# Expert rows combined and normalised inside the dense sums that read them

**Trace summary.** One profiled execution on the slowest core, in us unless ns is written; L12 is line 12 of the kernel. 1 busy time (PEld: TensorE's weight loads), 2 busy tenths in 40 slices (PEclk: granted clock), 3 DMA queues, 4 the chain that ended last, 5 costly groups with the idle time before them and its releaser, 6 DMA issues. The chain is left out here.

```text
span 6657.1 us, 91573 instructions
## 1 busy us (share of the span) xinstructions
PE 5195.0 (78%) x22747; PEld 3550.6 (53%) x22748; DVE 3514.9 (53%) x7704; ACT 2499.8 (38%) x5918; POOL 1679.7 (25%) x1614
## 2 busy tenths in 40 slices
PE   6939998999796999998999497674756666326886
PEld 3516664444584777766788375463334444213476
DVE  9837777778553444443000334324489999664111
ACT  7947774666230000002223000232456565311343
POOL 5877770000011000001111300144334444010012
PEclk9979998999798999998999799786767777668888
DMA  1113333333363222220356421365234444310055
GB/s 30 23 20 99 102 101 111 151 150 152 114 198 90 70 71 70 73 63 30 112 188 197 131 71 38 102 198 164 68 95 134 135 134 135 84 47 2 26 153 170
DMA packets 407368, 682.81 MB, mean 103 GB/s; under 512 B 72610, under 2 KB 304813, under 8 KB 406573
## 3 DMA queue, kind: packets, MB, share of 16 engines
q1 hardware_dynamic: 328684, 490.20, 22.9%
q0 software_dynamic: 74016, 186.25, 10.3%
q10 hardware_dynamic: 4512, 4.46, 0.2%
HBM read 511.42 MB, written 169.02 MB: 102 GB/s over the span
## 5 line engine op out<-in xcount | busy, mean ns | idle before, releaser
L1784 POOL DMA_INDIRECT e_xb<-table,source x188 | 180.7, 961 | 2383.7 <-issue 1925.1
L1099 DVE TENSOR_TENSOR a_diff<-a_cu 128x640 f32<-128x640 uint16 x480 | 396.2, 825 | 628.0 <-PE a_pa L1137 628.0
L995 PE MATMUL ty_pc<-ty_ohr,ty_ohl 128*128 128x512 bf16 (+1 forms) x3416 | 661.2, 357 | 2.5 <-DVE ty_ohl L934 2.5
L2629 POOL DMA_INDIRECT mx_at_rows<-heads,mx_at_ix x416 | 483.6, 1162 | 617.4 <-PE mx_at_pa L2675 514.6
L1137 PE MATMUL a_pa<-a_diff,y_sb 128*128 128x320 f32 (+1 forms) x2000 | 549.0, 435 | 63.4 <-DVE a_diff L1106 63.4
L1762 DVE TENSOR_TENSOR e_ys<-e_py,e_bl 128x256 f32<-128x256 f32 x188 | 79.9, 425 | 970.4 <-PE e_py L1711 970.4
L1741 ACT ACTIVATE e_h<-e_phid,e_b 128x256 f32<-128x256 f32 (+1 forms) x760 | 333.1, 438 | 689.0 <-PE e_phid L1699 671.6
L969 ACT CAST ty_new<-ty_pc 128x512 uint16<-128x512 f32 x854 | 449.8, 542 | 265.2 <-PE ty_pc L995 265.2
L1699 PE MATMUL e_phid<-e_xt,e_w 128*128 128x256 f32 (+1 forms) x2800 | 526.2, 346 | 2.9 <-ACT e_xt L1729 2.9
L1711 PE MATMUL e_py<-e_wl,e_h 128*128 128x256 f32 x2288 | 512.4, 379 | 0.0
L995 PEld LDWEIGHTS ty_pc<-ty_ohr,ty_ohl 128*128 128x128 bf16 x3416 | 314.0, 98 | 349.8 <-DVE ty_ohl L934 4.2
(11 more groups left out here) (611 smaller groups left out, 8992.4 us busy)
## 6 DMA issues: line engine op xcount, KB each, us to landing
counts<-ty_snap SPq DMA_DIRECT2D x122, 800.0 KB, 3.3
a_cu<-counts SPq DMA_DIRECT2D x500, 160.0 KB, 2.2
mx_work<-bc SPq DMA_DIRECT2D x160, 320.0 KB, 3.6
e_w<-in_L_ffn_W SPq DMA_DIRECT2D x33, 1024.0 KB
e_wl<-in_L_ffn_W SPq DMA_DIRECT2D x32, 1024.0 KB, 7.9
e_wl<-in_L_ffn_Wd SPq DMA_DIRECT2D x32, 1024.0 KB, 5.7
ybuf<-e_ys POOLq DMA_DIRECT2D x78, 256.0 KB
e_w<-in_L_ffn_w SPq DMA_DIRECT2D x16, 1024.0 KB
```

Source lines behind the costliest of these rows:

```text
L995: mm = pe.matmul(pc[:, q, 0:w], ohl[:, h, j, ts(q, P)], ohr[:, h, j, 0:w], start=j == 0, stop=j == ROWS - 1)
L1099: v.tensor_tensor(diff[:, m % DIFFS, :], cu[:, s % R, :], cu[:, (s - 1) % R, :], ALU.subtract).then_inc(done, 1)
L2629: g.indirect_dma_start(self.rows[:, h * STEP + j, :], None, self.table, bass.IndirectOffsetOnAxis(ap=self.ix[:, h, j:j + 1], axis=0)).then ...
```

**Timings so far.**

| | us |
|---|---|
| median of 3 runs | 6660.32 |
| lowest, highest | 6659.06, 6661.24 |
| the profiled execution's own time | 6658.88 |
| its span | 6657.1 |
| TensorE busy in the span | 5195.0 (78%) |
| VectorE busy | 3514.9 (53%) |
| ScalarE busy | 2499.8 (38%) |
| GpSimd busy | 1679.7 (25%) |
| mean granted TensorE clock | 0.877 of full speed |

**Reference program.**

```python
x = x + _L0_ffn_ref(_layernorm(x, axis=-1)[None], ...)[0]
x = x + _L1_gnn_ref(_layernorm(x, axis=-1), edge_index, L1_gnn_W, L1_gnn_b)
x = x + _L1_ffn_ref(_layernorm(x, axis=-1)[None], ...)[0]
x = x + _L2_gnn_ref(_layernorm(x, axis=-1), edge_index, L2_gnn_W, L2_gnn_b, L2_gnn_gamma, L2_gnn_beta)
```

**Change tried.** The phases c1 and c3 are gone, and `dense_layers` takes a `Gathered` source, the scale and a destination. GpSimd's gathers run within the phase of the sums. In the first pass, VectorE combines and normalises five tiles (function `level`) right ahead of the subtracts of steps 0, 5, 10, 15 and 20, with the operations of c1 and c3 and groups of 5 throughout. TensorE waits at each step of that pass for the count `leveled` of its tile. ScalarE first issues the loads of the weights, then takes the five square roots. The wait for the weights on VectorE moves to the start of the second pass. a2 writes the rows to `k.y`, a4 to a buffer `xs` of its own in SBUF; the stores to `table` and the loads from it are gone. The class `Gathered` is moved up in the file and unchanged.

```diff
 class Gathered:
...
-def dense_layers(nc, name, k, counts, layers, table=None):
+def dense_layers(nc, name, k, counts, layers, source, scale, dest, eps=1e-5):
...
-    parts = ((0, 1), (1, 5), (5, 15), (15, NT))
...
-        xld = ph.sems("xld", len(parts), "hardware") if table is not None else None
-        diffed, looped, multiplied, summed, taken, transformed, freed, scaled, passed = (
-            ph.sem(n) for n in ("diffed", "looped", "multiplied", "summed", "taken", "transformed", "freed", "scaled", "passed"))
+        source.begin(nc, k, ph)
+        chain, measured, varied, root, leveled = (ph.sem(n) for n in ("chain", "measured", "varied", "root", "leveled"))
+        st = ph.sb("st", [P, NT, 6])
+        mean, var, dif, rstd = (ph.sb(n, [P, NT]) for n in ("mean", "var", "dif", "rstd"))
+        diffed, looped, multiplied, summed, taken, transformed, freed, scaled, advanced = (
+            ph.sem(n) for n in ("diffed", "looped", "multiplied", "summed", "taken", "transformed", "freed", "scaled", "advanced"))
...
-        xs = [ph.sb("xs", [P, NT, D]) if table is not None else k.y]
+        xs = [ph.sb("xs", [P, NT, D]) if dest is None else dest]
...
-                if table is not None:
-                    for (t, n), s in zip(parts, xld):
-                        a.dma_start(xs[0][:, t:n, :], table[t * P:n * P, :].rearrange("(t p) d -> p t d", p=P)).then_inc(s, 16)
                 for i, l in enumerate(turned):
                     _, w, bias = layers[l]
                     a.dma_start(wsb[:, i, :, :], w.rearrange("(k p) n -> p k n", p=P)).then_inc(wld, 16)
                     a.dma_start(bb[:, i, :], bias.partition_broadcast(P)).then_inc(wld, 16)
+                for g in range(NG):
+                    a.wait_ge(varied, g + 1)
+                    a.activation(rstd[:, ts(g, G)], var[:, ts(g, G)], ACT.Sqrt).then_inc(root, 1)
...
-                for s in xld or ():
-                    a.wait_ge(s, 16)
+
+            @b.gpsimd
+            def _(g):
+                source.fetch(g)
 
             @b.vector
             def _(v):
+                c = Chain(v, chain)
                 v.sem_inc(diffed, R)
+
+                def level(g):
+                    tiles, s = range(g * G, g * G + G), ts(g, G)
+                    source.update(v, tiles)
+                    for t in tiles:
+                        v.wait_ge(source.added, t + 1)
+                        v.bn_stats(st[:, t, :], k.x[:, t, :]).then_inc(measured, 1)
+                    v.wait_ge(measured, tiles[-1] + 1)
+                    c(v.tensor_tensor(mean[:, s], st[:, s, 1], st[:, s, 4], ALU.add))
+                    c(v.tensor_scalar(mean[:, s], mean[:, s], 0.5, None, ALU.mult))
+                    c(v.tensor_tensor(dif[:, s], st[:, s, 1], st[:, s, 4], ALU.subtract))
+                    c(v.tensor_tensor(dif[:, s], dif[:, s], dif[:, s], ALU.mult))
+                    c(v.tensor_scalar(dif[:, s], dif[:, s], 0.25, eps, ALU.mult, ALU.add))
+                    c(v.tensor_tensor(var[:, s], st[:, s, 2], st[:, s, 5], ALU.add))
+                    c(v.scalar_tensor_tensor(var[:, s], var[:, s], 1.0 / D, dif[:, s], ALU.mult, ALU.add))
+                    v.sem_inc(varied, 1)
+                    v.wait_ge(root, g + 1)
+                    c(v.reciprocal(rstd[:, s], rstd[:, s]))
+                    c(v.tensor_tensor(rstd[:, s], rstd[:, s], scale[:, s], ALU.mult))
+                    for t in tiles:
+                        v.tensor_scalar(xs[0][:, t, :], k.x[:, t, :], mean[:, t:t + 1], rstd[:, t:t + 1], ALU.subtract, ALU.mult).then_inc(leveled, 1)
...
-                v.wait_ge(wld, 32 * len(turned))
                 loops = 0
                 for n, s, m in steps():
+                    if n == 0 and s % G == 0:
+                        level(s // G)
+                    if n == 1 and s == 0:
+                        v.wait_ge(wld, 32 * len(turned))
                     v.wait_ge(near[s % R], 16 * (m // R + 1))
...
-                    if l == 0 and p == 0 and xld and s in [t for t, _ in parts]:
-                        pe.wait_ge(xld[[t for t, _ in parts].index(s)], 16)
+                    if n == 0:
+                        pe.wait_ge(leveled, s + 1)
                     if l and p == 0:
...
-        refresh(nc, "c1", k, Gathered(ybuf[0:16 * BLOCK, :], 1), scale=k.dinv, keep=True)
-        dense_layers(nc, "a2", k, counts, [("next", a["L1_gnn_W"][0], a["L1_gnn_b"][0]), ("next", a["L1_gnn_W"][1], a["L1_gnn_b"][1]), ("sums", None, None)])
+        dense_layers(nc, "a2", k, counts, [("next", a["L1_gnn_W"][0], a["L1_gnn_b"][0]), ("next", a["L1_gnn_W"][1], a["L1_gnn_b"][1]), ("sums", None, None)],
+                     Gathered(ybuf[0:16 * BLOCK, :], 1), k.dinv, k.y)
...
-        refresh(nc, "c3", k, Gathered(ybuf[0:nb * BLOCK, :], 2), scale=k.dinv, table=table)
-
-        dense_layers(nc, "a4", k, counts, [("keep", a["L2_gnn_WT"], a["L2_gnn_b"])], table)
+        dense_layers(nc, "a4", k, counts, [("keep", a["L2_gnn_WT"], a["L2_gnn_b"])], Gathered(ybuf[0:nb * BLOCK, :], 2), k.dinv, None)
```

More of the change, by code:

```diff
@@ L1002, in _, with __init__, begin, fetch @@
                     add(rounds, u)
-def dense_layers(nc, name, k, counts, layers, table=None):
+class Gathered:
+    RING = 16
+    def __init__(self, ybuf, choices):
+        self.ybuf, self.choices = ybuf, choices
+    def begin(self, nc, k, ph):
+        self.k = k
+        self.landed = [RowDma(nc, n, 16 * self.choices * len(range(n, NT, self.RING))) for n in range(self.RING)]
+        self.once, self.added, self.passed = ph.sem("once"), ph.sem("added"), ph.sem("passed")
+        self.rows = ph.sb("rows", [P, self.RING, self.choices, D])
+    def fetch(self, g):
+        back = self.k.back
+        for t in range(NT):
+            if t >= self.RING:
+                g.wait_ge(self.added, t - self.RING + 1)
+                g.sem_inc(self.passed, 1)
+            for q in range(self.choices):
+                g.indirect_dma_start(self.rows[:, t % self.RING, q, :], None, self.ybuf,
+                                     bass.IndirectOffsetOnAxis(ap=back[:, q * NT + t:q * NT + t + 1], axis=0)).then_inc(self.landed[t % self.RING].sem, 16)
+    def update(self, v, tiles):
+        x, coef = self.k.x, self.k.coef
+        for q in range(self.choices):
+            last = q == self.choices - 1
+            for t in tiles:
+                if q == 0:
+                    self.landed[t % self.RING].wait(v, 16 * self.choices * (t // self.RING + 1))
+                else:
+                    v.wait_ge(self.once, t + 1)
+                v.scalar_tensor_tensor(x[:, t, :], self.rows[:, t % self.RING, q, :], coef[:, q * NT + t:q * NT + t + 1], x[:, t, :],
+                                       ALU.mult, ALU.add).then_inc(self.added if last else self.once, 1)
+def dense_layers(nc, name, k, counts, layers, source, scale, dest, eps=1e-5):
     W, R, DIFFS, EARLY, LATE = NP // NG, 5, 4, 3, 8
     H, TILES, BANKS = W // 2, G, 2 * KD
-    parts = ((0, 1), (1, 5), (5, 15), (15, NT))
     PASSES = len(layers) * NG
@@ L1046, in _ @@
                             sp.wait_ge(diffed, (l * NG + p) * NT + s + 2)
-                            sp.sem_inc(passed, 1)
+                            sp.sem_inc(advanced, 1)
                             sp.dma_start(cu[:, s % R, :], counts[ds(slots[s % R] * P, P), ds(p * W, W)]).then_inc(near[s % R], 16)
@@ L1850, in update @@
             v.scalar_tensor_tensor(x[:, t, :], self.tmp[:, t % G, :], 0.0, x[:, t, :], ALU.max, ALU.add).then_inc(self.added, 1)
[L1853 to L1890, removed]
 def refresh(nc, name, k, source, scale=None, table=None, keep=False, dest=None, gate=None, spill=None, eps=1e-5):
```

**Effect.** Change in run time: -1.2%.

| | before | after |
|---|---|---|
| median, us | 6660.78 (4 runs) | 6577.12 (4 runs) |
| lowest, highest | 6659.06, 6665.13 | 6574.34, 6586.86 |
| ratio, 95% interval | | 0.9876 (0.9859 to 0.9893) |
| profiled execution | 6658.88 | 6586.86 |

A forecast was written before the change was run, and what follows sets the result against it. At each seam TensorE idles behind a chain of GpSimd and VectorE, which could overlap its sums. 35.2 (a2) + 52.4 (a4) - 2.4 (late counts) = 85.2 us off 6658.9 is 6573.7; the median stands 1.4 higher: 6575, range 6564 to 6590.

The forecast's parts named there:

- a2's start: In a2, TensorE starts when the first group of rows ends, at 2067.3 and not 2106.44: 39.1 us earlier.
- the shared queues: In each seam, loads of counts and weights share DMA queues with the first gathers: nothing taken, 1 us at worst.
- a2's waits: In a2's first pass, TensorE idles 0.9 us, then three times 1.0, waiting for VectorE's groups: 3.9 us.
- a4's start: In a4, TensorE starts at 3734.3 and not at 3803.68: 69.4 us earlier.
- a4's waits: In a4's first pass, TensorE idles 3.1 us, then three times 3.2, waiting for VectorE's groups: 12.7 us.
- the clock's: In a4's first pass, TensorE's clock halves behind waits: half of three groups (2.6) and 1.7 in the last, 4.3 us.
- Late counts: In both first passes, the fifth step's counts arrive about when wanted: 0.3 us for each of eight groups, 2.4 us.
- Rival (A): In a4, each gather meeting a subtract waits for it: 6 to 7 us more, 6582; chance 0.12.
- (B): Counts late by 2 us in each of eight groups, if gathers crowd the queues: 6589; chance 0.05.
- (C): TensorE's clock stays half all first pass: a4 alone 6607, chance 0.04; both stages 6654, chance 0.02.
- (D): Slower than before: slow gathers set the pace, passing 85 us from one each 2.8; 6708 at 3.5; chance 0.02.

The follow-up runs named there:

- late: Changed kernel, with SP asking for first counts only after three added tiles and ScalarE loading weights after the second group's root; 6575.7 us.
- fill: Changed kernel, plus four unused TensorE matmuls ahead of steps 5, 10, 15 and 20 in a4's first pass; 6579.6 us.
- drain_fill: As fill, and in the first passes each subtract must end before VectorE issues the next; 6575.0 us.
- ring8: Changed kernel with 8 buffers of differences instead of 4, so VectorE may be 8 steps ahead; 6578.6 us.
- best2: ring8 with weights loaded as in late, a2's first counts asked for as in late, and scaled rows made by ScalarE as in act_rows; 6562.3 us.
- act_rows: Changed kernel with ScalarE making the five scaled rows of a group instead of VectorE, which adds one small operation; 6564.8 us.
- drain: Changed kernel with only a wait between subtracts of the first passes, each ending before the next is issued; 6580.0 us.
- after_again: The changed kernel run and profiled once more, with nothing altered; 6574.2 us, ratio to before 0.9868.
- a4_alone: Kernel before with only the second seam joined (c3 into a4), c1 and a2 left as before; 6610.0 us, ratio 0.9913.

**Why the prediction was right, and where its terms were not.**

- **a2's start.** Forecast 39.1 us. TensorE started 16.8 us after the first gather (2069.93 - 2053.15), where 14.9 was counted: 1.9 short. The step that failed is the one that took nothing for the shared queues and gave it 1 us at worst; late showed what it was.
- **a2's waits.** Forecast 0.9 and three of 1.0; measured 1.07, 0.69, 0.70 and 0.70. Groups came 11.7 us apart where 11.8 was counted. The clock held.
- **a4's start.** 23.4 us after the first gather, counted 23.1.
- **a4's waits.** First group 16.35 us (16.4 counted). Then 15.33, 15.20 and 15.24 where 14.0 was counted at full clock. fill gave 13.9 with the clock held, so the count was right and the rest, 3.8 us in three groups, is the clock's. I had 4.3, spread otherwise: half of three groups and the last. It fell in all three and not behind the last.
- **Late counts.** 2.4 us forecast, next to nothing found: in the changed kernel's first passes the fifth subtract waited for TensorE, not for counts. This term was wrong and covered the missing 1.9 us of a2's start.
- **Rival (A), held gathers.** Given 0.12, and it half happened: gathers were held, 7 us in a4's 50, but VectorE waited for rows by only 0.26 us behind group 0, so they cost that kernel next to nothing. The way it prices them was wrong: not a whole subtract for each. A gather that a lone subtract delayed ended 0.82 us behind that subtract's end and took at most 1.60 us (drain_fill), and a few were held for all four. The Trainium skill's "SBUF — State Buffer", section "Who interferes with whom", says that copies, casts and `tensor_scalar` operations on VectorE can contend with GpSimd in a two-port mode. The scaled rows are `tensor_scalar` operations, but the traces don't bear that out as the cause of the hold: in the changed kernel's a4 the gather ahead of each of the three of 3.28 us began beside the scaled rows and took 0.95 us, and the held one began 0.48 us behind the end of these operations. The same section of the Trainium skill says that an instruction with two SBUF inputs contends with a GpSimd instruction that reads SBUF, and also that in a probe `tensor_tensor` didn't stall a DMA. The prediction left the second half out. The lone subtracts here did delay gathers, by up to 0.65 us, so the measurement sides with the first half. That doesn't give 3 us: in ring8, best2 and act_rows gathers got through between the subtracts. Why the hold can last over all four stays open.
- **Rivals (B), (C) and (D)** didn't occur: counts weren't late, the clock returned within each group, and the gathers' mean was 1.4 us apart, half of (D)'s point. (C) in both stages took 2162.7 for the end of a2's pass before; the working that it used for a4 gives 2161.73 + 1.6 = 2163.3, which changes its 6654 by under 1 us.

The seams gave 86.0 where the sum had 85.2. That the errors cancelled (1.9 of start against 2.4 of counts) is luck. The medians moved by 83.7; the profiled execution by only 72. The remainder lies outside the seams: between them the two profiles take 3711.17 - 2161.73 = 1549.4 and 3683.44 - 2128.77 = 1554.7 us, behind the second 6657.1 - 3858.55 = 2798.6 and 6585.1 - 3778.55 = 2806.6. In the other profiles of kernels whose phases there are the same, these stretches took 1546.8 to 1554.5 and 2798.5 to 2812.6, with the old seams as with the new. So nothing here says that it is the change; what sets it wasn't tried.

**What to carry to other kernels.**

Where an in-order engine stands between a gather and a matmul, write down each engine's pace per group beside the lead that the buffers allow; the difference is the wait. Here the time of a group at full clock came out within 0.1 us (11.7 for 11.8 in a2, 13.9 for 14.0 in a4) and a2's waits within 0.3. Measure an overlap by the time of its own stretch, not by the total. When two slow things run side by side, take both away in one run as well as each alone: each may show nothing by itself.

**What was not expected of the hardware.**

- A gather issued by GpSimd (0.95 us, 128 rows) took 3.28 to 3.92 us where VectorE ran five scaled-row operations of 0.36 us and then four subtracts of 0.83 us without a pause; with a wait after each subtract at most 1.73 us in steps of that form, with the rows on ScalarE and no such wait at most 1.47. It isn't each time: with the same operations on VectorE, three of 23 such gathers took 1.40 us or less. Ten updates back to back with two SBUF inputs (4.04 us) left gathers at 1.3 us or less, but for one of 2.47 us in the changed kernel and one in drain, which began in them and ended 0.83 us behind the last.
- In these first passes TensorE's clock fell to half behind waits of 1.9 to 4.9 us in most cases but not in all. It fell behind 1.91 us in after_again (0.57 granted in the 4 us that follow) and 2.00 in a4_alone; it held behind 2.69 in the changed kernel and in a4_alone, 2.68 in after_again and 2.84 in drain, each the last wait of a4's first pass. It held behind every wait up to 1.85 us. So the length of a wait alone doesn't tell. Behind such a wait a group of 40 recorded matmuls took 11.0 us at 2.4 GHz and up to 12.7 with its first steps at 1.2 GHz.
